# Routing three batches into one pool and one into another, with the choice of experts moved within the attention schedule

## The chip, the cores and the metric

The kernel runs on one core of a Trainium2 chip. Its engines are TensorE (PE; its weight loads are PEld), VectorE (DVE), ScalarE (ACT), GpSimd (POOL) and SyncE (SP, which only issues DMAs). The metric is the device time of one execution in microseconds; the figure for a kernel is the median of its runs. A profile is one execution, recorded by the hardware profiler.

## The reference

```python
x = x + cross_attention(layernorm(x), ctx, ctx)   # 4 batches x 512 tokens x 128, 16 heads of 8, 77 keys
xf = layernorm(x).reshape(2048, 128)
sel = sigmoid(xf @ expert_sel.T)                  # 64 experts
sel_val, sel_idx = top_k(sel, 4)                  # 4 experts for each token
gates = zeros((N, 64)).at[arange(N)[:, None], sel_idx].set(sel_val)
h = einsum('nd,kde->nke', xf, keys)               # every expert 128 x 128
out = einsum('nke,kev->nv', relu(h) * gates[:, :, None], values)
x = x + out
```

Only the four chosen experts of a token have a gate other than zero, so the kernel computes those alone.

## The kernel before

**Attention** goes over the four batches in a loop, `for n in range(B)`. Period n holds the scores, exponentials and attends of batch n on TensorE and ScalarE (`scores`, `exps`, `attend`: ten of each, over key tiles `v`), the first scores of batch n + 1 for their maxima (`scores_for_max`, `maxima`: eight steps `u`), and what closes batch n - 1: normalisation, projection, residual, the second layer norm (`norm2_stats` on DVE, `rstd2` on POOL, `norm2` on ScalarE), its transposition and the logits of the 64 experts (`turn_xn2`, `logits` on TensorE, `exp_logits` on ScalarE). `shift_rows(n)` is the first instruction of period n on TensorE. Each engine's order is written out by hand, and every engine works through its own list in order; semaphores join them.

**Routing.** `choose(n)` (DVE) takes the four largest weights of a token and their numbers, builds the one-hot `OH` and its sum, the mask. `count(n)` (TensorE) counts the mask's ones by triangular matmuls; DVE's `route_copy`, `route_counts`, `route_tiles`, `route_places`, `route_products`, `route_sums` and `route_slots` turn the counts into one slot number per token and choice. Batch n is routed two periods after its attention, so batch 0 in period 2, batch 1 in period 3, batch 2 after attention, batch 3 within the expert loop. The slots are sorted by expert into tiles of 128 rows. There are two pools of tiles, `GROUP = (2, 2)`: batches 0 and 1 fill tiles 0 to 95, batches 2 and 3 tiles 96 to 191. `table(i)` writes the list of the experts of a pool's tiles.

**Scatter.** POOL writes the normed rows of a batch to `sorted_rows` in DRAM by 16 indirect DMAs (`scatter`, 128 rows each), in one list with `rstd1`, `rstd2`, `add_bo`, `spread_keys` and `spread_values`, which prepare attention. `take_slots(n)` waits for batch n's slots.

**Experts.** 48 chunks of four tiles: SP loads a chunk's rows (`load_rows`), TensorE turns them (`turn_rows`), multiplies by the keys (`times_keys`, L1459) and the values (`times_values`, L1471); ScalarE copies the turned rows and the expert's keys, DVE does the relu (`relu_hidden`) and copies the product out (`copy_out`), SP stores it to `result_rows`. SP loads nothing before `scattered[0]` has counted all scatters of the first pool; before the first chunk of the second pool it waits for `scattered[1]`.

**Return.** POOL gathers the results of each of 16 tiles of tokens by four indirect DMAs (L641), batch by batch. Before a batch's first gather it waits for the stores of the first `FULL[n]` tiles, rounded up to chunks: 20, 24, 44 and 48 chunks for batches 0 to 3. DVE then sums a tile's four rows with their gates into one of two buffers (`ot`, L1210), and SP stores that to the output; a buffer is used again when its store has landed (`o_out`).

```python
FULL = [TILE0[i] + ((u + 1) * T * P * TOPK - NE) // P + NE for i, u in zip(POOL, UNIT)]
chunks = min(-(-FULL[n] // CH), TILE0[grp + 1] // CH)
```

Of the kernel before, what the change touches and what calls it, by code (L numbers as in the profile page):

```python
# [47 lines left out]
GROUP = (2, 2)  # L48
# [7 lines left out]
UNIT = [n - FIRST[i] for n, i in enumerate(POOL)]  # L56
FULL = [TILE0[i] + ((u + 1) * T * P * TOPK - NE) // P + NE for i, u in zip(POOL, UNIT)]
# [9 lines left out]
def block_kernel(nc, x, ctx_in, tau, fside, Wq, bq, Wk, bk, Wv, bv, Wo, bo, esel, keys, values, out, xs, ys):  # L67
# [3 lines left out]
    with ExitStack() as stack:  # L71
# [44 lines left out]
        iota_e = sb("iota_e", [P, NE])  # L116
# [34 lines left out]
        xn2T = aT  # L151
# [6 lines left out]
        tidf = sb("tidf", [P, T, 8])  # L158
# [5 lines left out]
        rt = [sb(f"rt{u}", [P, CNT]) for u in range(max(GROUP))]  # L164
        cum = sb("cum", [P, NE])
# [7 lines left out]
        sbase = [sb(f"sbase{u}", [P, NE]) for u in range(max(GROUP))]  # L173
# [4 lines left out]
        slotf = sb("slotf", [P, T * TOPK])  # L178
        slots = sb("slots", [P, NT * TOPK], I32)
        sloti = sb("sloti", [P, T * TOPK], I32)  # L180
# [25 lines left out]

        early = [pt1[:, j * CH * P:(j + 1) * CH * P] for j in (NU - 2, NU - 1)]
# [24 lines left out]
        cnts = [psO, psA[:, 0], psA[:, 2], psA[:, 3]]  # L232
        tabs = [psA[0:1, 1], psA[0:1, 2]]
        turned = [psM] * (B - 1) + [psA[:, 3]]
        lgs = [psM] * (B - 1) + [psA[:, 2]]
# [116 lines left out]
        ej_done = sem("ej_done")  # L352
        ejT_ps = sem("ejT_ps")
# [102 lines left out]
        def _(pool):  # L456
# [152 lines left out]
            spread_keys(2, 0)  # L609
            rstd2(0)  # L610
            add_bo(2)
            rstd1(3)
# [3 lines left out]
            rstd2(1)  # L616
# [30 lines left out]
        def _(act):  # L647
# [42 lines left out]
            def copy_stack(n, k):  # L690

                act.wait_ge(isd0_set, 2)
                for gi in range(NG):
# [3 lines left out]
            def copy_shifts(n, k):  # L697

                act.wait_ge(mT_ps, n + 1)
                for gi in range(NG):  # L700
# [15 lines left out]
            def copy_xn2T(n):  # L716
                act.wait_ge(xn2T_ps, n + 1)
                a.copy(xn2T[:], turned[n][:, 0:L]).then_inc(xn2T_sb, 1)
# [15 lines left out]
            copy_stack(0, 0)  # L734
            norm1(1)
            for n in range(B):
# [16 lines left out]
                if n:  # L753
                    copy_xn2T(n - 1)
                exps(n, k, 7, 9)
                if n + 2 < B:
                    norm1(n + 2)
                if n:
# [773 lines left out]
```

## Time and profile before

| | |
|---|---|
| median of 3 runs | 319.27 us (319.08 to 320.41) |
| profiled execution: time, span | 318.2 us, 316.5 us |
| instructions in the profile | 5992 |
| granted TensorE clock, mean of the span | 0.832 |
| busy: PE, PEld, DVE, ACT, POOL | 228.2, 206.7, 198.7, 133.6, 171.1 us |

The span runs from the first to the last instruction of the profiled execution; its own time is 1.7 us longer. A timeline gives instructions of one engine in order of time, those of a kind that follow each other merged; what stands in brackets is the idle time before an instruction and what ended it. The chain of waits is followed back from the last instruction, or from the end of a window, to what released each step. A granted clock of 1.00 is 2.4 GHz, 0.50 is 1.2 GHz. L12 is line 12 of the kernel.

### The profile page before, as it was taken

To read this page: it belongs to the slowest core of one execution; us is meant where nothing else is said; L and a number is where in the kernel's file an instruction comes from. 1 tells how busy PE (TensorE), PEld (TensorE's weight loads), DVE (VectorE), ACT (ScalarE), POOL (GpSimd) and SP (SyncE) were. 2 spreads that over 40 slices of the span, in tenths; PEclk is the share of its full clock that TensorE was granted. 3 is DMA by queue.
4 is the path that set the end of the run, shared out by engine and by line. 5 is a ranking of instruction groups with operands and counts; after the bars stand their busy time and mean duration, and the time that the engine had idled before them with its cause. 6 is when DMAs were issued, how large, how long until landed. Compare 5 with 4: busy or idle time off the path is not lost.

```text
span 316.5 us, 5992 instructions
## 1 busy us (share of the span) xinstructions
PE 228.2 (72%) x1645; PEld 206.7 (65%) x1646; DVE 198.7 (63%) x518; ACT 133.6 (42%) x370; POOL 171.1 (54%) x253
## 2 busy tenths in 40 slices
PE   0799799799698699722497889999999999400000
PEld 0456389599497599612496889999999999300000
DVE  7889327555988785497059656566666566777421
ACT  1432555685674434121335445656565656000000
POOL 6679203164054877647773774006777710777770
PEclk9976579999899956955579999999999999855555
DMA  5999999990000101101735688787988884533220
GB/s 150 330 405 344 291 291 298 405 366 7 0 1 19 50 33 47 54 9 57 223 122 191 197 264 290 220 265 236 294 273 284 281 283 179 177 92 87 79 67 17
DMA packets 35488, 57.59 MB, mean 182 GB/s; under 512 B 5531, under 2 KB 10895, under 8 KB 35471
## 3 DMA queue, kind: packets, MB, share of 16 engines
q1 hardware_dynamic: 30511, 48.83, 47.3%
q0 software_dynamic: 4096, 8.40, 8.9%
q10 hardware_dynamic: 864, 0.16, 0.3%
q8 instruction: 8, 0.13, 0.2%
q14 instruction: 9, 0.07, 0.1%
HBM read 26.96 MB, written 30.41 MB: 181 GB/s over the span
## 4 chain that ended last, share of the span: by engine, by line
PE 51%; DVE 14%; POOL 12%; DMA 9%; issue 7%; ACT 3%; SPq 2%; POOLq 0%; ACTq 0%; DVEq 0%
PE psO L1320 11%; PE psB L1459 10%; POOL qs L641 9%; PE psA L1449 5%; PE psO L1471 5%; DMA PT<-sorted_rows 4%; PE psM L1471 4%; PE psA L1277 3%; PE psB L1300 2%; POOL sorted_rows L541 2%; DVE mx L858 2%; DMA result_rows<-PT 2%; PE psA L1263 2%; DMA PT<-in_L_xcond_Wo_dram 2%; DVE PT L1168 1%
## 5 line engine op out<-in xcount | busy, mean ns | idle before, releaser
L541 POOL DMA_INDIRECT sorted_rows<-xn_sb,slots x64 | 64.3, 1004 | 26.1 <-issue 18.6
L1161 DVE TENSOR_SCALAR PT<-psB 128x512 f32<-128x512 f32 x48 | 33.1, 690 | 32.6 <-PE psB L1459 32.1
L1459 PE MATMUL psB<-PT 128*128 128x128 f32 x384 | 53.0, 282 | 0.7 <-ACT PT L773 0.7
L768 ACT COPY PT<-psA 128x512 f32<-128x512 f32 x48 | 28.1, 585 | 57.6 <-PE psA L1449 57.6
L1459 PEld LDWEIGHTS psB<-PT 128*128 128x128 f32 x384 | 48.5, 198 | 1.2 <-ACT PT L768 1.1
L1320 PEld LDWEIGHTS psO<-Vb,PT 128*128 128x128 f32 x320 | 45.3, 211 | 3.4 <-DVE a_sb L878 1.2
L641 POOL DMA_INDIRECT PT<-result_rows,slots x32 | 30.3, 946 | 30.2 <-DMA result_rows<-PT 21.1
L1320 PE MATMUL psO<-Vb,PT 128*128 128x72 f32 x320 | 43.8, 290 | 0.7 <-DVE a_sb L878 0.7
L641 POOL DMA_INDIRECT qs<-result_rows,slots x32 | 30.5, 954 | 23.0 <-DMA result_rows<-PT 13.5
L773 ACT COPY PT<-keys_sb 128x128 f32 x192 | 42.9, 299 | 0.0
L1449 PE MATMUL psA<-ident,PT 128*128 128x128 f32 x192 | 30.2, 283 | 10.2 <-DMA PT<-sorted_rows 10.2
L858 DVE TENSOR_REDUCE mx<-psA 128x8 f32<-128x616 f32 x32 | 24.9, 795 | 18.5 <-PE psA L1277 18.4
L1449 PEld LDWEIGHTS psA<-ident,PT 128*128 128x128 f32 x192 | 23.4, 147 | 10.9 <-issue 9.2
L707 ACT ACTIVATE PT<-psB 128x512 f32<-128x512 f32 x40 | 23.1, 597 | 16.6 <-PE psB L1300 10.7
L1471 PE MATMUL psO<-vals_sb,PT 128*128 x192 | 26.3, 281 | 1.6 <-DVE PT L1161 1.6
L1471 PE MATMUL psM<-vals_sb,PT 128*128 x192 | 25.6, 276 | 1.5 <-DVE PT L1161 1.5
L500 POOL TENSOR_TENSOR Ks<-K,hmask 128x308 fp32r<-128x308 f32 x16 | 11.5, 751 | 27.0 <-PE psB L1304 22.4
L1471 PEld LDWEIGHTS psO<-vals_sb,PT 128*128 128x128 f32 x192 | 24.2, 198 | 1.8 <-issue 1.8
L1471 PEld LDWEIGHTS psM<-vals_sb,PT 128*128 128x128 f32 x192 | 23.4, 192 | 1.9 <-issue 1.9
L513 POOL TENSOR_TENSOR rs<-ve,mhalf 128x4 f32<-128x4 f32 x8 | 8.2, 1026 | 29.1 <-DVE ve L830 29.1
L1168 DVE COPY PT<-psO 128x512 f32<-128x512 f32 x24 | 16.6, 690 | 8.3 <-PE psO L1471 4.9
L1168 DVE COPY PT<-psM 128x512 f32<-128x512 f32 x24 | 16.6, 690 | 8.3 <-DMA result_rows<-PT 4.6
(199 smaller groups left out, 353.8 us busy)
## 6 DMA issues: line engine op xcount, KB each, us to landing
sorted_rows<-zero SPq DMA_DIRECT2D x48, 256.0 KB, 5.0
PT<-sorted_rows SPq DMA_DIRECT2D x48, 256.0 KB, 3.8
result_rows<-PT SPq DMA_DIRECT2D x48, 256.0 KB
sorted_rows<-xn_sb,slots POOLq DMA_INDIRECT x64, 2.2
out_dram<-xn SPq DMA_DIRECT2D x16, 64.0 KB, 1.7
x_sb<-in_x_dram SPq DMA_DIRECT2D x1, 768.0 KB, 6.8
PT<-result_rows,slots POOLq DMA_INDIRECT x32, 3.8
qs<-result_rows,slots POOLq DMA_INDIRECT x32, 2.6
```

The source lines that it names most:

```text
L541: g.indirect_dma_start(out=xs[:, :], out_offset=bass.IndirectOffsetOnAxis(ap=slots[:, j:j + 1], axis=0), in_=xn2_sb[:, j // TOPK, :], in_o ...
L641: g.indirect_dma_start(out=gb[j // TOPK][:, j % TOPK, :], out_offset=None, in_=ys[0:chunks * CH * P, :], in_offset=bass.IndirectOffsetOnAx ...
L707: a.activation(PT[0][:, v, :], psB[v % 2][:], ACT.Exp, scale=SCALE).then_inc(exp_done, 1)
L768: a.copy(xT[k], psA[:, k, :]).then_inc(g_xT_sb, 1)
L773: ins = a.copy(ke[k][:, j * P:(j + 1) * P], keys_sb[:, bass.ds(es[j], 1), :].rearrange("p a d -> p (a d)"))
L858: v.tensor_reduce(mx[k][:, t, 8 * p:8 * p + 8].rearrange("p (a h) -> p a h", a=2), psA[:, 2 * p:2 * p + 2, 0:R].rearrange("p a (h s) -> p ...
L1161: v.tensor_scalar(hT[k], psB[k][:], 0.0, None, ALU.max).then_inc(g_h_sb, 1)
L1168: v.tensor_copy(yb[k], (psO, psM)[k][:]).then_inc(g_y_sb, 1)
L1320: ins = t_.matmul(psO[:, t * OC:(t + 1) * OC], PT[0][:, v, t * P:(t + 1) * P], Vb[n % 2][:, v, :], start=(j == 0 and t == 0), stop=(j == U ...
L1449: ins = t_.transpose(psA[:, k % 2, j * P:(j + 1) * P], xg[k][:, j, :], ident[:])
L1459: ins = t_.matmul(psB[k][:, j * P:(j + 1) * P], ke[k][:, j * P:(j + 1) * P], xT[k][:, j * P:(j + 1) * P], start=True, stop=True)
L1471: ins = t_.matmul((psO, psM)[k][:, j * D:(j + 1) * D], hT[k][:, j * P:(j + 1) * P], vals_sb[:, bass.ds(es[j], 1), :].rearrange("p a d -> p ...
```

## The change

`GROUP` becomes `(3, 1)`: batches 0 to 2 fill tiles 0 to 111 (28 chunks), batch 3 fills tiles 112 to 191. By the same formulas batch 2's gathers wait for 28 chunks. Batch 0 is chosen at the end of period 1 (`choose(0)`) and routed from the head of period 2 (`one_hot(0)` and on); batch 1 is chosen and routed at the head of period 3. Batch 2's second norm, transposition, logits, choice and route, and all of batch 3's, come after attention and before the first chunk; DVE's expert loop holds no routing any more. `choose` is split into `choose`, `one_hot` and `keep_gates`; `iota_e` and `tidf` are bf16. Third members of a pool need a running base per expert (`ebase`, two instructions more for a joining batch). The sums write integers, so one cast goes. The count of batch 0 goes to another bank. At the head of a period ScalarE copies shifted rows in halves, with the query's copy between, and TensorE stacks the next queries before it projects the last batch. The diff, cut to its core:

```diff
-GROUP = (2, 2)
+GROUP = (3, 1)
...
+JOINED = [sum(u > 0 for u in UNIT[:n]) for n in range(B + 1)]
...
-        iota_e = sb("iota_e", [P, NE])
+        iota_e = sb("iota_e", [P, NE], BF16)
...
-        tidf = sb("tidf", [P, T, 8])
+        tidf = sb("tidf", [P, T, 8], BF16)
...
-        cnts = [psO, psA[:, 0], psA[:, 2], psA[:, 3]]
+        cnts = [psA[:, 0], psA[:, 0], psA[:, 0], psA[:, 3]]
...
@@ POOL
             spread_keys(2, 0)
+            rstd1(3)
+            add_bo(2)
             rstd2(0)
-            add_bo(2)
-            rstd1(3)
             spread_values(2)
             spread_keys(3, 1)
-            rstd2(1)
             add_bo(3)
             spread_values(3)
             take_slots(0)
-            scatter(11)
-
+            scatter(4)
+            rstd2(1)
+            scatter(12)
+
+            take_slots(1)
+            scatter(4)
             rstd2(2)
+            scatter(7)
+            rstd2(3)
             scatter(5)
-            take_slots(1)
-            scatter(8)
-
-            rstd2(3)
-            scatter(8)
             for n in range(2, B):
                 take_slots(n)
                 scatter(len(scatters))
@@ ScalarE
-                copy_shifts(n, k)
+                copy_shifts(n, k, 0)
+                if more:
+                    copy_q(n + 1)
+                copy_shifts(n, k, 1)
                 if n:
                     copy_aT(n - 1)
                 if more:
-                    copy_q(n + 1)
+                    copy_stack(n + 1, 1 - k, 0, 2)
                 exps(n, k, 0, 2)
                 if more:
-                    copy_stack(n + 1, 1 - k)
-                exps(n, k, 2, 5)
-                if n:
+                    copy_stack(n + 1, 1 - k, 2, NG)
+                late = 2 * (n == 2)
+                exps(n, k, 2, 4 + late)
+                if 0 < n < B - 1:
                     norm2(n - 1)
-                exps(n, k, 5, 7)
-                if n:
+                exps(n, k, 4 + late, 6 + late)
+                if 0 < n < B - 1:
                     copy_xn2T(n - 1)
...
-            copy_aT(B - 1)
-            norm2(B - 1)
-            copy_xn2T(B - 1)
-            exp_logits(B - 1)
+            norm2(2)
+            copy_aT(3)
+            copy_xn2T(2)
+            exp_logits(2)
+            norm2(3)
+            copy_xn2T(3)
+            exp_logits(3)
@@ DVE, the order from period 0 on (the loop over n goes)
+            norm1_stats(2)
+            low_q(1)
+            maxima(1, 1, 0, 4)
+            normalise(0, 0)
+            norm1_stats(3)
+            maxima(1, 1, 4, 2 * T)
+            split_max(1, 1)
+
+            normalise(0, 1)
+            low_q(2)
+            residual(0)
+            norm2_stats(0)
+            maxima(2, 0, 0, 4)
+            normalise(1, 0)
+            maxima(2, 0, 4, 6)
+            choose(0)
+            maxima(2, 0, 6, 2 * T)
+            split_max(2, 0)
+
+            one_hot(0)
+            normalise(1, 1)
+            route_copy(0)
+            route_counts(0)
+            low_q(3)
+            route_tiles(0)
+            route_bases(0)
+            route_places(0)
+            route_products(0, 0)
+            route_products(0, 1)
+            maxima(3, 1, 0, 1)
+            route_sums(0, 0)
+            route_sums(0, 1)
+            maxima(3, 1, 1, 2)
+            route_slots(0)
+            residual(1)
+            norm2_stats(1)
+            maxima(3, 1, 2, 5)
+            normalise(2, 0)
+            keep_gates(0)
+            maxima(3, 1, 5, 2 * T)
+            split_max(3, 1)
+
+            choose(1)
+            one_hot(1)
+            normalise(2, 1)
+            route_copy(1)
...
+            route_number(1)
+            normalise(3, 0)
+            residual(2)
+            norm2_stats(2)
+            keep_gates(1)
+            normalise(3, 1)
+            residual(3)
+            norm2_stats(3)
+            choose(2)
+            one_hot(2)
+            keep_gates(2)
+            route_copy(2)
...
+            route_number(2)
+            table(0)
+            choose(3)
+            one_hot(3)
...
+            route_number(3)
+            table(1)
@@ TensorE
-                if n:
-                    turn_a(n - 1)
+                if n >= 2:
+                    count(n - 2)
                 if more:
                     project_q(n + 1)
-                if n >= 2 and more:
-                    count(n - 2)
+                if n:
+                    turn_a(n - 1)
                 scores(n, k, 0, 2)
-                if n:
-                    project_out(n - 1)
...
                 if more:
                     stack_q(n + 1, 1 - k)
+                if n:
+                    project_out(n - 1)
                 scores(n, k, 2, 3)
                 attend(n, 0)
+                turn = 4 if n == 2 else 2
                 for u in range(2 * T):
                     if more:
                         scores_for_max(n + 1, 1 - k, u)
                     if 3 + u < NU:
                         scores(n, k, 3 + u, 4 + u)
+                    if 0 < n < B - 1 and u == turn:
+                        turn_xn2(n - 1)
+                    if 0 < n < B - 1 and u == turn + 1:
+                        logits(n - 1)
...
-                    if n and u == 3:
-                        turn_xn2(n - 1)
-                    if n and u == 5:
-                        logits(n - 1)
...
             turn_a(B - 1)
+            turn_xn2(B - 2)
             project_out(B - 1)
+            logits(B - 2)
             count(B - 2)
             turn_xn2(B - 1)
             logits(B - 1)
+            turn_table(0)
+            count(B - 1)
+            turn_table(1)
...
                 step((0, m), 16 * ((m + 1) // UN + 1))
-                if m == 1:
-                    count(B - 1)
-                if m == UN:
-                    turn_table(1)
```

## Rows read from the trace of the kernel before

**Rows 1.** Chain of waits, 126 to 158 us: start us, us, what.

```profile
148.69 2.23 DMA sorted_rows<-xn_sb,slots
...
150.94 2.71 DMA PT<-sorted_rows
...
153.79 1.10 PE psA L1449 x4
```

**Rows 2.** Timeline of POOL: start us, us, engine line op out<-in xcount [idle before <-releaser].

```profile
98.78 1.23 POOL L541 DMA_INDIRECT sorted_rows<-xn_sb,slots  x1 [3.14 <-DVE slots L1036]
...
138.06 1.04 POOL L513 TENSOR_TENSOR rs<-ve,mhalf 128x4 f32<-128x4 f32 x1 [4.52 <-DVE ve L830]
139.18 0.20 POOL L515 TENSOR_TENSOR nm<-nmean,rs 128x4 f32<-128x4 f32 x1
...
149.96 0.95 POOL L541 DMA_INDIRECT sorted_rows<-xn_sb,slots  x1 [0.30 <-issue]
...
168.88 1.14 POOL L541 DMA_INDIRECT sorted_rows<-xn_sb,slots  x1 [0.31 <-issue]
```

**Rows 3.** Chain of waits, 255 to 317 us.

```profile
265.56 2.02 DMA result_rows<-PT
...
268.34 0.94 POOL qs L641
...
307.37 2.55 DMA qs<-result_rows,slots
...
309.94 0.36 DVE xn L1210
```

**Rows 4.** Timeline of DVE, from the last chunk on.

```profile
272.25 0.69 DVE L1168 COPY PT<-psM 128x512 f32<-128x512 f32 x1 [0.44 <-PE psM L1471]
272.86 0.34 DVE L1210 SCALAR_TENSOR_TENSOR xn<-PT,gates,x_sb 128x128 f32<-128x128 f32 x1
...
295.14 0.35 DVE L1210 SCALAR_TENSOR_TENSOR xn<-qs,gates,x_sb 128x128 f32<-128x128 f32 x1 [0.89 <-DMA out_dram<-xn]
```

**Rows 5.** Timeline of PE in the expert loop, products with the values.

```profile
164.27 1.06 PE L1471 MATMUL psM<-vals_sb,PT 128*128 x8
...
185.31 1.06 PE L1471 MATMUL psO<-vals_sb,PT 128*128 x8
...
187.53 1.06 PE L1471 MATMUL psM<-vals_sb,PT 128*128 x8
```

**Rows 6.** Timeline of DVE in attention: one-hot, residual and statistics, route.

```profile
82.05 1.23 DVE L917 TENSOR_TENSOR OH<-iota_e,tidf 128x1024 bf16<-128x1024 f32 x1
83.31 0.43 DVE L922 TENSOR_TENSOR OH<-OH 128x512 bf16<-128x512 bf16 x1
...
87.73 0.69 DVE L887 TENSOR_TENSOR x_sb<-psM,x_sb 128x512 f32<-128x512 f32 x1 [0.40 <-PE psM L1338]
...
89.93 0.16 DVE L830 TENSOR_SCALAR ve<-mv 128x4 f32<-128x4 f32 x1
...
114.30 0.22 DVE L940 TENSOR_TENSOR cum<-rt 128x64 f32<-128x64 f32 x1
...
122.01 0.18 DVE L1036 TENSOR_TENSOR slots<-srow,sloti 128x16 int32<-128x16 int32 x1
```

**Rows 7.** Timeline of PE: first instruction of periods 2 and 3, last attends.

```profile
79.03 0.39 PE L1286 MATMUL psM<-identb,negm 128*128 128x128 bf16 x4
...
105.69 0.39 PE L1286 MATMUL psM<-identb,negm 128*128 128x128 bf16 x4
...
126.83 3.69 PE L1320 MATMUL psO<-Vb,PT 128*128 128x72 f32 x32
```

**Rows 8.** Timeline of ACT: the second norm of batch 3.

```profile
139.42 1.65 ACT L659 ACTIVATE xn_sb<-x_sb,nm,rs 128x128 f32<-128x128 f32 x4 [6.72 <-POOL nm L515]
```

**Rows 9.** Two stretches: us, busy (x) of PE, PEld, DVE, ACT, POOL, then PEclk, DMA, GB/s.

```profile
83.98:87.40 3.42, 3.28 (x19) 3.02 (x19) 2.92 (x12) 1.18 (x3) 0.00 (x0) 0.50 0.00 0
111.28:124.92 13.64, 13.64 (x63) 12.87 (x61) 10.71 (x43) 5.79 (x12) 10.27 (x10) 0.50 0.12 40
```

More of the change, by code:

```diff
@@ L172, in block_kernel @@
         excl = sb("excl", [P, NE])
-        sbase = [sb(f"sbase{u}", [P, NE]) for u in range(max(GROUP))]
+        sbase = sb("sbase", [P, NE])
+        ebase = sb("ebase", [P, NE])
         thr = sb("thr", [P, NE])
@@ L717, in copy_xn2T @@
                 act.wait_ge(xn2T_ps, n + 1)
-                a.copy(xn2T[:], turned[n][:, 0:L]).then_inc(xn2T_sb, 1)
+                a.copy(xn2Ts[n], turned[n][:, 0:L]).then_inc(xn2T_sb, 1)
             def exp_logits(n):
@@ L911, in choose, with one_hot @@
                 dve.wait_ge(idx_done, n + 1)
-                v.tensor_copy(tidf[:], tidx[:]).then_inc(tidf_done, 1)
+                with nc.allow_low_precision(reason="expert numbers below 64: exact"):
+                    v.tensor_copy(tidf[:], tidx[:]).then_inc(tidf_done, 1)
+            def one_hot(n):
                 dve.wait_ge(tidf_done, n + 1)
@@ L1004, in route_products @@
                 dve.wait_ge(pos_done, n + 1)
[L1005 to L1018 removed]
+                if n:
+                    dve.wait_ge(slotf_done, 2 * n - 1 + h)
@@ new lines, in route_products, with route_sums @@
+                v.tensor_tensor(prods[n][h], OH[:, t0:t0 + T // 2],
+                                pos[:, t0:t0 + T // 2].rearrange("p t e -> p t () e").broadcast_to([P, T // 2, TOPK, NE]),
+                                ALU.mult).then_inc(prod_done, 1)
+            def route_sums(n, h):
+                dve.wait_ge(prod_done, 2 * n + h + 1)
+                if n:
+                    dve.wait_ge(slots_done, n)
+                with nc.allow_low_precision(reason="one slot number and zeros: exact"):
+                    v.tensor_reduce(sloti[:, h * 8:h * 8 + 8], prods[n][h].rearrange("p t k e -> p (t k) e"),
@@ L1109, in _ @@
             values(3)
-            for n in range(B):
-                k = n % 2
-                more = n + 1 < B
-                late = n >= 2
-                if n:
-                    normalise(n - 1, 1)
-                if n + 2 < B:
-                    norm1_stats(n + 2)
-                if late:
-                    choose(n - 2)
-                if more:
-                    low_q(n + 1)
-                if late:
-                    route_copy(n - 2)
-                if late and more:
-                    route_counts(n - 2)
-                    route_tiles(n - 2)
-                if n:
-                    residual(n - 1)
-                    norm2_stats(n - 1)
-                if late and not more:
-                    route(n - 2)
-                if more:
-                    maxima(n + 1, 1 - k, 0, 1)
-                    if late:
-                        route_places(n - 2)
-                    maxima(n + 1, 1 - k, 1, 2)
-                    if late:
-                        route_products(n - 2)
-                    maxima(n + 1, 1 - k, 2, 3)
-                    if late:
-                        route_sums(n - 2)
-                    maxima(n + 1, 1 - k, 3, 4)
-                    if late:
-                        route_slots(n - 2)
-                normalise(n, 0)
-                if more:
-                    maxima(n + 1, 1 - k, 4, 2 * T)
-                    split_max(n + 1, 1 - k)
@@ L1149, in _ @@
-            normalise(B - 1, 1)
-            table(0)
-            choose(B - 2)
-            residual(B - 1)
-            norm2_stats(B - 1)
-            route_copy(B - 2)
-            route(B - 2)
-            choose(B - 1)
+            norm1_stats(2)
[8 more added lines that the diff above has]
+            residual(0)
@@ L1404, in _ @@
                     turn_xn1(n + 1)
+                if n >= 2:
+                    count(n - 2)
+                if more:
+                    project_q(n + 1)
                 if n:
                     turn_a(n - 1)
+                scores(n, k, 0, 2)
                 if more:
-                    project_q(n + 1)
-                if n >= 2 and more:
-                    count(n - 2)
-                scores(n, k, 0, 2)
+                    stack_q(n + 1, 1 - k)
                 if n:
                     project_out(n - 1)
-                if n >= 2 and not more:
-                    count(n - 2)
-                if more:
-                    stack_q(n + 1, 1 - k)
                 scores(n, k, 2, 3)
                 attend(n, 0)
+                turn = 4 if n == 2 else 2
                 for u in range(2 * T):
```

197 lines of the change are left out of this document (102 added, 95 removed).

## The prediction

> **What bounds the kernel now.** I read the chain of waits first, at its two ends, then each engine's timeline there, and last the busy table with the granted clock. The kernel has three stages, and no engine bounds all of them. Attention runs until 130.5 us; the experts run until about 272; then POOL and DVE bring the results home until 316.5.
>
> The joint between attention and experts is POOL's. SP loads no row before all scatters of the first pool have landed; the last one leaves POOL at 148.69, lands after 2.23, the load takes 2.71 more, and TensorE turns its first chunk at 153.79 [rows 1]. So 5.10 us lie between the last scatter's start and the experts' start, and the scatters are paced by POOL: 15 steps from 149.96 to 168.88, 1.261 us each [rows 2].
>
> The end is POOL's too. The store of chunk 44, issued at 265.56, lands after 2.02 and lets batch 2's gathers start at 268.34; batch 3's follow them without a gap, the last one starts at 307.37, lands after 2.55, and the last tile is summed from 309.94 [rows 3]. 32 gathers stand behind chunk 44, though the experts end 4.6 us after it.
>
> **The change, part by part.** Times are on the clock of the profiled execution (318.2 us, span 316.5); the median of the runs shown is 319.27, so 1.1 is added at the end.
>
> *The tail.* With pools of three and one, batch 2 lies in the first 28 chunks, so its 16 gathers go beside the experts. Before, the first gather that waited for chunk 44 started 2.78 us after that chunk's store was issued [rows 3]; the last chunk is copied out at 272.94 [rows 4], so batch 3's gathers start at 275.7. The last of them starts 15 x 1.259 = 18.9 later (31 steps from 268.34 to 307.37) and lands at 297.2: 12.7 earlier than now. But something else is late next: DVE sums a tile into one of two output buffers and waits for that buffer's store. From 272.86 to 295.14 it took 12 tiles, 1.857 us each [rows 4], with all their gathers long landed. At that pace tile 15 starts at 272.86 + 15 x 1.857 = 300.7, not at 309.94. The tail gives 9.2, not 12.7.
>
> *The expert loop.* Routing batch 3 now stands inside it, on DVE, and TensorE waits. Chunk 1's product starts at 164.27, chunk 8's at 185.31: 21.0 us for seven steps, against 2.22 for a step from there (187.53) [rows 5], or 15.6. After the change DVE has finished batch 3's route before the first chunk. That gives back 5.5, and 0.4 for the count that stood between chunks 0 and 1: 5.9. Together the two ends give **15.1**.
>
> *The start of the experts.* SP now waits for 48 scatters, batch 2's among them. If batch 2's first scatter starts at S, TensorE starts at S + 18.92 + 5.10. So the time is 318.2 + (S + 24.0 - 153.8) - 15.1 = S + 173.3, and **the change breaks even at S = 144.9**. What is left is to find S, batch 2's slot numbers plus 0.3 (the gap of two scatters, [rows 2]).
>
> *Periods 0 and 1.* Layer-norm statistics of batch 3 move from the head of period 1 into period 0, ahead of four maxima that DVE reads out back to back. The block costs 1.6 us (87.73 to 90.09, less the residual of 0.7 at its start [rows 6]), and TensorE waits for those maxima: +1.3. In period 1 the stacked queries go ahead of the output projection and bring the head forward by 0.6, but batch 0's second norm is now turned two steps earlier, while the projection before it is later: about 1.9 of waiting. I put period 2's start at 79.0 [rows 7] + 1.3 + 1.4 = **81.7**.
>
> *Period 2.* DVE's order from its start: one-hot 2.0 (from 82.05: the comparison 1.23, two sums of 0.43 and 0.3 [rows 6]), normalise 0.8, wait for the count, copy, counts, low query part, tiles, bases, places, products: to +8.0; maximum 0 when TensorE gives it, +9.3; sums, a maximum, slot numbers: +12.9. These are estimates from DVE's timeline. That is 94.6 for batch 0, whose first scatter goes at 98.78 now [rows 2]. But POOL now issues four scatters before the reciprocal deviation of batch 1: 5.3 (0.3, a first one of 1.23, and three more at 1.26) and 1.3 for that (rs from 138.06, nm to 139.38 [rows 2]), 0.3 between, then ScalarE's norm 1.65 [rows 8]: batch 1's rows are ready at +21.6. TensorE reaches their transposition at +16.7, since DVE does residual and statistics (87.73 to 90.09, 2.4 [rows 6]) and maximum 2 before its buffer is free. It waits **4.9 us**, with scores, attends and the period's end queued behind. Then transposes, scores, the copy, the logits and five attends: +29.8, against 26.7 now (79.03 to 105.69 [rows 7]). Period 3 starts at 111.5; 1.0 for the clock, below: 112.5.
>
> *Period 3.* Choosing batch 1 and its one-hot stand ahead of the normalisation; they take as long as now, and the first attend comes some 6.6 us in. Transposition and logits of batch 2 are out of this period. At the full clock the rest is ten attends of 0.9 (four take 3.69 from 126.83 [rows 7]), 2.4 for the scores between them and 0.5 for the normalisation, which stands behind the route: the end at 112.5 + 18.5. But the clock falls in this head today: at the lower level (1.2 of 2.4 GHz, granted 0.50) from 111.28 to 124.92, with the engine busy throughout; in period 2 the same fall lasted from 83.98 to 87.40 [rows 9]. Before the first TensorE waited for a mask and then had little but attends; before the second it waited likewise, then had count, scores and projection. The new head has its long idle first and that dense work after, so the short spell is nearer: 1.0 here, and 1.0 after the wait in period 2. The end comes at **132.0** (130.5 now [rows 7]). Bounds: 0, and 8 to 9 for a spell that lasts to the end.
>
> *After attention.* Here the change pays most. Today batch 2's logits stand in period 3 and its choice begins as attention ends. Now all of it follows: normalise 0.9; ScalarE is held by the norm of batch 2, which waits for POOL behind four scatters of batch 1, until +3.5 with its next copy; projection, copy, logits, exponential to +6.7; residual and statistics 2.4 hidden in part, choice 2.1, one-hot 2.0: +11.3; count and copy +12.7; and the route itself 8.1: from 114.30 to 122.19 it took 7.9 [rows 6], less the cast of 0.2 that goes, plus two instructions of 0.2. Slots at +20.8, so S = 132.0 + 20.8 + 0.3 = **153.1**. By then POOL is done with batch 1 (its slots at 125.3, 16 scatters and two deviations, 23.7: 149.0). Batch 3's route, 12 us, hides behind the 24 us in which batch 2 is scattered and loaded; without that cover it would cost those 12.
>
> Edits at nothing: four zeroing DMAs move ahead of the experts' weights on SP, which are needed only when the experts start; the new waits of `choose` and `count` are on work that DVE has already done in its own order; the maxima cover the routing of batch 0 as today.
>
> *The one-hot in bf16.* Its comparison, 1024 elements with fp32 operands, takes 1.23; the sum of 512 elements all in bf16 takes 0.43 [rows 6], so 0.7 would be the other end. I keep 1.23. The Trainium skill ("VectorE: DVE Perf Modes", section "What auto-detection actually checks") says that two results a cycle need every tensor in 16 bits with a step of one; the expert number is broadcast along the innermost dimension, a step of zero, so by that rule this edit gains nothing. By the other end S comes 1.6 earlier, for three one-hots on its path.
>
> Sum: 153.1 + 173.3 = 326.4, and 1.1: **327.5 us**. The experts start at 177.1, 23.3 later, for 15.1 given back.
>
> **Rivals.** *POOL stays fed (faster).* If slot numbers come before POOL asks for them, 48 scatters run without a gap from 94.9: 47 x 1.261 + 3 x 1.5 for deviations + 5.1, the experts start at 163.8, and the time is 319.3 + 10.0 - 15.1 = 314.2. It decides at S = 143.3 (0.5% faster). For it: batch 0's slots come earlier, and POOL idles 4.52 us today before its deviation at 138.06 [rows 2]. Against it: it needs attention to end by 122, and batch 1's slots cannot come before period 3 runs; POOL would wait there from 117 to 125. Without any of the waits that I added (1.9, 4.9, 2.0 for the clock, 1.6 for the one-hot) the time is 317.
>
> *The clock stays low (slower still).* If the spell lasts 13.6 us or to the end of period 3, as its 13.6 now, the end comes 4 to 8 later: 331 to 335.
>
> *The tail gain is not had.* The change would not do what it says if gathers beside the experts slowed their loads: up to 9.2 back, 336. Against it: 32 gathers run from about 215 to 255 today, and the steps keep their 2.22.
>
> **How the numbers follow.** My forecast, with waits of a microsecond or two more or less, has 0.58; the low clock 0.17; the lost tail 0.04; attention with few of the added waits (317.7 to 321) 0.10; POOL fed or nearly 0.11. About 0.5%, 1.6 us, is what a measurement of this kernel can tell from no change. So faster 0.11, same 0.10, slower 0.79. The range leaves out half of POOL fed and the top of the low clock and lost tail: 317 to 334.
>
> **What would show it.** Right: POOL's 48th scatter starts near 172, the experts near 177, TensorE waits some 5 us in period 2 for batch 1's transposition, steps of 2.22 from chunk 2 on, 16 gathers after the last chunk, and a last tile that waits for an output store and not for a gather. Wrong: slots of batch 2 before 145, or an end of attention before 125; then the sum turns over.

## The result: 2.3% slower, and the profile after

The changed kernel takes 326.76 us (325.28 to 327.19) against 319.17 (317.05 to 320.41) beside it: a ratio of 1.0232, 95% interval [1.0199, 1.0266]. The forecast was 327.5 in a range of 317 to 334. The profiled execution took 327.14 us, its span is 325.4. Period 0 begins 1.64 us later in it than in the execution of before (34.79 against 33.15 us); it begins between 33.4 and 35.8 in the other kernels below, one of them the kernel before but for its output buffers (35.36). So I take these 1.64 off where I compare.

| | forecast | measured |
|---|---|---|
| period 2 starts | 81.7 | 82.38 (80.74 without the 1.64) |
| slots of batch 0, after that | 12.9 | 14.7 |
| TensorE waits for batch 1's normed rows | 4.9 | 4.25 |
| period 2, with its clock | 30.8 | 34.1 |
| period 3 to the last attend | 19.5 | 19.3 |
| slots of batch 2, after that | 20.8 | 19.6 |
| S, first scatter of batch 2 | 153.1 | 155.72 (154.1) |
| experts start | 177.1 | 180.46 (178.8) |
| expert loop, against before | -5.9 | -5.38 |
| its end to the last tile, against before | -9.2 | -9.52 |
| last tile to the end of the span | 0 | -2.9 |

TensorE's timeline (start, us, engine, line, operation, idle time and what ended it) has the marks: periods 2 and 3, the wait in period 2, the end of attention, the first chunk.

```profile
82.38 0.39 PE L1335 MATMUL psM<-identb,negm 128*128 128x128 bf16 x4
...
105.46 1.11 PE L1293 MATMUL psM<-ident,xn_sb 128*128 128x128 f32 x4 [4.25 <-ACT xn_sb L662]
...
116.52 0.39 PE L1335 MATMUL psM<-identb,negm 128*128 128x128 bf16 x4
...
136.72 0.66 PE L1375 MATMUL psO<-ident,a_sb 128*128 128x128 f32 x4 [0.91 <-DVE a_sb L889]
...
180.46 1.94 PE L1505 MATMUL psA<-ident,PT 128*128 128x128 f32 x8 [17.45 <-DMA PT<-sorted_rows]
```

The last of these answers to the 153.79 of [rows 1]: TensorE is ready at 163.0 and stands for 17.45 us. The chain of waits from 92 to 110 us tells where the 4.25 us of period 2 come from: slot numbers, four scatters, then the deviation that ScalarE and TensorE need.

```profile
96.87 0.19 DVE slots L1068
...
97.35 1.23 POOL sorted_rows L544
...
101.42 0.96 POOL sorted_rows L544
...
102.40 1.06 POOL rs L516
...
103.52 0.22 POOL nm L518
...
103.76 1.65 ACT xn_sb L662 x4
...
105.46 1.11 PE psM L1293 x4
```

POOL's timeline has the first scatters of batches 1 and 2, the last of batch 2, and the last gather, to be read against [rows 2]: POOL now idles 9.48 and 3.45 us for the slot numbers of batches 1 and 2. Before, the first scatters of both followed the last of the batch ahead (at 122.48 and 148.69) without a wait, at 123.75 and 149.96.

```profile
129.09 0.96 POOL L544 DMA_INDIRECT sorted_rows<-xn_sb,slots  x1 [9.48 <-DVE slots L1068]
...
155.72 0.95 POOL L544 DMA_INDIRECT sorted_rows<-xn_sb,slots  x1 [3.45 <-DVE slots L1068]
...
175.39 0.96 POOL L544 DMA_INDIRECT sorted_rows<-xn_sb,slots  x1 [0.30 <-issue]
...
317.46 0.95 POOL L644 DMA_INDIRECT qs<-result_rows,slots  x1 [0.31 <-issue]
```

DVE's timeline at the end answers to [rows 4]: tiles now wait for the store of their output buffer, not for a gather.

```profile
316.61 0.35 DVE L1257 SCALAR_TENSOR_TENSOR xn<-qs,gates,x_sb 128x128 f32<-128x128 f32 x1 [0.94 <-DMA out_dram<-xn]
...
320.28 0.35 DVE L1257 SCALAR_TENSOR_TENSOR xn<-qs,gates,x_sb 128x128 f32<-128x128 f32 x1 [0.69 <-DMA out_dram<-xn]
...
321.71 0.35 DVE L1257 SCALAR_TENSOR_TENSOR xn<-qs,gates,x_sb 128x128 f32<-128x128 f32 x1
```

So: 25.0 us lost before the experts, 5.38 won in their loop, 9.52 behind it, 2.9 at the very end, and 1.64 of the execution: 8.9, as the spans say.

### The profile page after: what moved, and what is told of

Its sections match the earlier page's. It is cut to its first block, busy times and chain, and to the rows that moved or that the text cites. A ratio compares the mean times of both kernels' runs of the same rounds, so it can differ in the third digit from the quotient of the medians.

```text
span 325.4 us, 6015 instructions
## 1 busy us (share of the span) xinstructions
PE 225.9 (69%) x1645; PEld 203.8 (63%) x1646; DVE 198.5 (61%) x518; ACT 133.7 (41%) x370; POOL 171.4 (53%) x253
## 4 chain that ended last, share of the span: by engine, by line
PE 57%; DVE 19%; DMA 8%; POOL 7%; issue 5%; ACT 2%; SPq 1%; DVEq 0%; ACTq 0%; POOLq 0%
PE psB L1515 14%; PE psO L1367 7%; PE psA L1505 7%; PE psO L1527 7%; PE psM L1527 7%; POOL sorted_rows L544 6%; DMA out_dram<-xn 4%; DVE xn L1257 4%; DVE mx L869 3%; DMA PT<-in_L_xcond_Wo_dram 2%; PE psA L1326 2%; PE psA L1312 2%; PE psB L1349 1%; DVE OH L934 1%; PE psM L1387 1%
## 5 line engine op out<-in xcount | busy, mean ns | idle before, releaser
L544 POOL DMA_INDIRECT sorted_rows<-xn_sb,slots x64 | 63.4, 990 | 41.8 <-DVE slots L1068 23.7
L1367 PEld LDWEIGHTS psO<-Vb,PT 128*128 128x128 f32 x320 | 41.8, 199 | 2.6 <-DVE a_sb L889 1.2
L1367 PE MATMUL psO<-Vb,PT 128*128 128x72 f32 x320 | 41.2, 278 | 0.4 <-DVE a_sb L889 0.4
L1527 PE MATMUL psO<-vals_sb,PT 128*128 x192 | 25.8, 278 | 0.0
L1326 PE MATMUL psA<-Ks,qs 128*128 128x308 f32 x64 | 18.5, 375 | 3.9 <-DVE mx L869 3.2
```

Source lines behind the costliest of these rows:

```text
L544: g.indirect_dma_start(out=xs[:, :], out_offset=bass.IndirectOffsetOnAxis(ap=slots[:, j:j + 1], axis=0), in_=xn2_sb[:, j // TOPK, :], in_o ...
L1326: ins = t_.matmul(psA[:, gi, 0:R], qs[k][:, gi, t * P:(t + 1) * P], Ks[k][:, gi, 0:R], start=True, stop=True)
L1367: ins = t_.matmul(psO[:, t * OC:(t + 1) * OC], PT[0][:, v, t * P:(t + 1) * P], Vb[n % 2][:, v, :], start=(j == 0 and t == 0), stop=(j == U ...
L1527: ins = t_.matmul((psO, psM)[k][:, j * D:(j + 1) * D], hT[k][:, j * P:(j + 1) * P], vals_sb[:, bass.ds(es[j], 1), :].rearrange("p a d -> p ...
```

## Experiments

Ratios are to the kernel before, timed beside each kernel; the changed kernel has 1.0232.

### Is the price at the start that of batch 2's scatters, and the gain at the end that of the pools?

First, the pools alone put back, in the new order (the first pool's table is written as attention ends):

```diff
-GROUP = (3, 1)
+GROUP = (2, 2)
+            table(0)            # DVE, and turn_table(0) on TensorE: behind normalise(3, 1)
-            table(0)            # behind route_number(2)
+            route_far(3)
```

> The changed kernel with pools of two and two batches, as before, and its new order kept (batch 3 routed before the first chunk; the first pool's table written as attention ends). My theory: the loss at the start is the wait for batch 2's scatters and the gain at the end is the shorter queue of gathers, both from the pools alone. The experts then start as DVE and TensorE finish batch 3's route, near 164 (180.5 in the changed kernel, -16.5), the expert loop keeps about 113, and the tail is that of the kernel before, 37.7 (+9.5): 319.5 to 320. Rival: the order alone has made attention and routing late; then the start stays above 175 and the time is 330 or more.

Measured: 1.0063 [1.0034, 1.0091]. TensorE's timeline and DVE's last tile:

```profile
164.31 0.48 PE L1427 MATMUL psA<-ident,ej 96*1 96x96 f32 x2 [3.81 <-DVE ej L1005]
164.72 1.97 PE L1506 MATMUL psA<-ident,PT 128*128 128x128 f32 x8
```

```profile
314.42 0.35 DVE L1258 SCALAR_TENSOR_TENSOR xn<-qs,gates,x_sb 128x128 f32<-128x128 f32 x1 [3.45 <-DMA qs<-result_rows,slots]
```

The experts start right behind batch 3's table. Their loop takes 111.97 us (TensorE ends at 276.69), so the shorter loop is the order's gain and not the pools'. From there to the last tile it is 37.73, to the hundredth what it was before the change. The experts start 15.7 us earlier than in the changed kernel's profile, although period 2 is 3 us longer here (37.1 against 34.1, a longer spell of the low clock, below). Counted from the start of period 3 it is 19.2 (44.8 against 63.9), and 18.4 against the kernel with four output buffers (63.2, below), whose spell is as long. From the experts' end to the end of the span, two and two take 44.3 us and three and one 31.9. So the pools of three and one cost 18 to 19 us at the start and give 12.4 back at the end.

Second, the scatters of batch 2 left out (the rows of batch 2 keep zeros, so its share of the experts is missing):

```diff
-            sp.wait_ge(scattered[0], 16 * TG[0] * TOPK)
+            sp.wait_ge(scattered[0], 16 * 2 * T * TOPK)
                 take_slots(n)
+                if n == 2:
+                    scatters.clear()
```

> The changed kernel without the 16 scatters of batch 2 (their rows stay zero, so the output of batch 2 is not the reference's); everything else stays. My theory: the experts start 17 us earlier, when TensorE has nothing else to wait for (near 163.5), and expert loop and tail keep their lengths: 309.5. Rival: TensorE or SP is held by something beside these scatters, or the tail moves less than the start because POOL's later scatters and gathers collide; then 313 to 320.

Measured: 0.973 [0.9671, 0.979], or 310.6.

```profile
159.21 0.43 PE L1428 MATMUL psA<-ident,ej 80*1 80x80 f32 x2 [1.97 <-DVE lecmp L995]
159.57 1.97 PE L1507 MATMUL psA<-ident,PT 128*128 128x128 f32 x8
```

Period 1 begins 4.2 us earlier in this execution than in the changed kernel's (55.31 against 59.46), so the start lies at 163.7 on that clock: 16.7 earlier, and the time follows by 16. Period 2 is 3.3 us longer here, as in the kernel above; counted from the start of period 3 (115.64) the experts start 20.0 earlier. TensorE now waits for batch 3's table and not for rows, and loop and tail keep their lengths (112.7 and 28.05).

### Who makes the wait in period 2, and what does it cost?

One scatter instead of four ahead of the deviation:

```diff
             take_slots(0)
-            scatter(4)
+            scatter(1)
             rstd2(1)
-            scatter(12)
+            scatter(15)
```

> The changed kernel (326.8 us) with one edit: POOL issues one scatter of batch 0 instead of four before the reciprocal deviation of batch 1. My theory: TensorE's wait of 4.25 us for batch 1's normed rows in period 2 is made by POOL's queue. The deviation then starts about 99.8 instead of 102.4 (the statistics are ready at 99.8), the wait shrinks by 2.6 to about 1.7, period 3 and the experts' start come 2.6 earlier, and about 324.2 is left (323 if the low clock after the wait goes too). Rival: DVE's and POOL's work after it sets period 3 anyway, and the gap reappears before slot numbers of batch 1 or 2: no change, 326.8.

Measured: 1.0099 [1.0062, 1.0136], 4.2 us below the changed kernel. TensorE:

```profile
102.52 1.05 PE L1293 MATMUL psM<-ident,xn_sb 128*128 128x128 f32 x4 [1.69 <-ACT xn_sb L662]
...
111.53 0.39 PE L1335 MATMUL psM<-identb,negm 128*128 128x128 bf16 x4
```

The wait shrinks by 2.56, as the queue predicts, and S comes at 150.80. But period 2 is shorter by 4.6 (29.5 against 34.1): the other two go with the clock, which is at 0.50 for some 4 us here (102 to 106) and for 10 in the changed kernel (103 to 113). To take that alone, 24 transposes of a constant fill the wait in the next kernel, and the rows come as late as before:

```diff
                     if 0 < n < B - 1 and u == turn:
+                        if n == 2:
+                            pe.wait_ge(x1_done, 2)
+                            for _ in range(24):
+                                t_.transpose(psM[:, 0:P], ident[:], ident[:])
                         turn_xn2(n - 1)
```

> The changed kernel with 24 transposes of a constant on TensorE in period 2, in the place where it waits 4.25 us for batch 1's normed rows; they write a bank that is overwritten right after, so nothing else changes. My theory: the lower clock after that wait (0.50 from 105 to 112 in one execution, to 126 in three others of the same period) follows from TensorE standing idle. With the engine busy the clock stays at 1.00, period 2 takes 31 to 32 us instead of 34.1 to 37.1, and 323 to 325 is left. Rival: the low spell comes from something else than the idle time; the clock falls all the same, and the transposes at the lower clock outlast the wait: 327 to 329.

Measured: 1.0135 [1.0037, 1.0233]. The interval reaches the changed kernel's ratio, so the gain in time is not clear of the noise; the rows show what became of the clock. TensorE's timeline, and the stretches of 104 to 126 us (us, PE busy, PEclk, DMA share, GB/s):

```profile
101.90 2.78 PE L1482 MATMUL psM<-ident 128*128 128x128 f32 x24
106.32 0.66 PE L1293 MATMUL psM<-ident,xn_sb 128*128 128x128 f32 x4 [1.64 <-ACT xn_sb L662]
```

```profile
104.00:112.00 8.00, 6.10 (x49) 1.00 0.12 41
112.00:120.00 8.00, 5.19 (x41) 0.85 0.14 49
120.00:126.00 6.00, 6.00 (x46) 0.91 0.04 14
```

The same stretches of the changed kernel:

```profile
104.00:112.00 8.00, 6.54 (x27) 0.50 0.16 51
112.00:120.00 8.00, 5.28 (x46) 0.92 0.12 41
120.00:126.00 6.00, 5.84 (x39) 0.72 0.03 11
```

And of the kernel with four output buffers (below), whose attention is the changed kernel's, instruction for instruction:

```profile
104.00:112.00 8.00, 5.95 (x26) 0.50 0.13 43
112.00:120.00 8.00, 8.00 (x37) 0.50 0.15 51
120.00:126.00 6.00, 5.56 (x29) 0.50 0.03 9
```

With the engine kept at work the clock stays at 1.00 behind the wait, and period 2 takes 30.9. Without, after a wait of 4.25 to 4.27 us, it is at 0.50 (1.2 GHz) in every profiled execution; but that of the changed kernel has it back by 113, some 10 us after its fall, and the other three of this order (four buffers, pools of two and two, no scatters of batch 2) only after 20 to 24 us, though the engine is busy nearly throughout. Their period 2 takes 37.1, 37.1 and 37.4. What decides between the two lengths stays open.

### The one-hot of batch 0

It took 2.31 us in the changed kernel, those of batches 1 and 2 1.22, while POOL worked on batch 3's bias and values. These are moved behind and between the scatters:

```diff
-            add_bo(3)
-            spread_values(3)
             take_slots(0)
             scatter(4)
             rstd2(1)
-            scatter(12)
+            scatter(6)
+            spread_values(3)
+            scatter(6)
+            add_bo(3)
```

> The changed kernel with one edit: POOL prepares the values of batch 3 and adds the bias to its input between and after the scatters of batch 0, not at the head of period 2. My theory: the one-hot comparison of batch 0 took 2.31 us, against 1.22 for those of batches 1 and 2, because POOL ran elementwise work beside it. It comes back to 1.22, the slot numbers of batch 0 and all that follows 1.1 earlier: 325.7. Rival: the comparison is slow for another reason, or the values come late for the attends of batch 3: 326.8 to 328.

Measured: 1.0174 [1.0072, 1.0276]. The interval holds the changed kernel's ratio, so a gain in time is not shown; the rows show the comparison. POOL and DVE in the changed kernel:

```profile
82.19 1.27 POOL L534 TENSOR_TENSOR x_sb<-x_sb,bo_bc 128x512 f32<-128x512 f32 x1
83.42 1.28 POOL L564 TENSOR_TENSOR Vb<-vt,vmask 128x64 f32<-128x64 f32 x1
...
86.10 0.29 POOL L564 TENSOR_TENSOR Vb<-vt,vmask 128x64 f32<-128x64 f32 x1
```

```profile
82.24 2.31 DVE L934 TENSOR_TENSOR OH<-iota_e,tidf 128x1024 bf16<-128x1024 bf16 x1
```

and DVE and POOL in this kernel:

```profile
82.17 1.21 DVE L935 TENSOR_TENSOR OH<-iota_e,tidf 128x1024 bf16<-128x1024 bf16 x1
...
119.65 1.16 DVE L962 TENSOR_TENSOR cum<-rt 128x64 f32<-128x64 f32 x1
```

```profile
119.44 1.28 POOL L534 TENSOR_TENSOR x_sb<-x_sb,bo_bc 128x512 f32<-128x512 f32 x1
```

The comparison is back to 1.21, and the first scatter goes at 95.35, 2.0 earlier. The contention moved with POOL's work: a sum of 64 elements, 0.23 us in the changed kernel, takes 1.16 here and ends when POOL's addition ends. In both kernels the later of the two waits for the end of the other. The Trainium skill ("SBUF — State Buffer", section "Who interferes with whom") calls the ports that the two share an exclusive lock; these rows agree. The 2.0 us did not reach S in this execution (155.79): its low spell in period 2 lasted 20 us, to 120.

### Does the output buffer set the end?

Four buffers instead of two, in the changed kernel and in the one before:

```diff
-        ot = [xn1[:, k, :] for k in range(2)]
+        ot = [xn1[:, k, :] for k in range(4)]
-                if t >= 2:
-                    dve.wait_ge(o_out[t % 2], 16 * (t // 2))
+                if t >= 4:
+                    dve.wait_ge(o_out[t % 4], 16 * (t // 4))
```

> The changed kernel with four output buffers instead of two. My theory: after the change the last tiles wait for the store of the buffer that they use again, 1.84 us a tile; with four buffers the end is set by the last gather, which starts at 317.5 and lands 2.5 later, so the last tile starts at 320.0 instead of 321.7: 325.1. Rival: the gathers pace the last tiles already and the buffers cost nothing: 326.8.

> The kernel before with four output buffers instead of two. My theory: there the last tiles wait 3.3 to 3.5 us for their gathers and not for a buffer, so it gains nothing: ratio 1.000. Rival: the buffers cost time in both kernels; then 1 to 2 us less, ratio 0.995.

Measured: 1.0207 [1.0167, 1.0246] and 0.9992 [0.9937, 1.0046]. In the changed kernel with four buffers the last tile waits for its gather again:

```profile
320.36 0.35 DVE L1257 SCALAR_TENSOR_TENSOR xn<-qs,gates,x_sb 128x128 f32<-128x128 f32 x1 [3.34 <-DMA qs<-result_rows,slots]
```

The last tile comes 25.8 us after the last product, not 28.2. But the span ends 5.1 after that tile, not 3.7, and the time is the same within the intervals. My 1.7 were not had.

At the program's end each engine's queue has an operation called DRAIN. POOL's is long, and it is what comes last. Here are POOL's and SP's in the kernel before, in the changed kernel and in that with four buffers (line, queue, operation, duration in ns three times, then the start twice):

```profile
L71 POOLq DRAIN  x1: 22970/22970/22970, 293.3 to 293.3; - x1
L71 SPq DRAIN  x1: 13/13/13, 313.4 to 313.4; - x1
```

```profile
L72 POOLq DRAIN  x1: 19017/19017/19017, 306.0 to 306.0; - x1
L72 SPq DRAIN  x1: 13/13/13, 325.2 to 325.2; - x1
```

```profile
L72 POOLq DRAIN  x1: 18873/18873/18873, 306.4 to 306.4; - x1
L72 SPq DRAIN  x1: 13/13/13, 323.8 to 323.8; - x1
```

POOL's ends at 316.3, 325.0 and 325.3, each within 0.4 us of the end of the span. SP, which has then seen the output stores land, is ready 2.9 us before that in the first kernel, 0.2 after it in the second and 1.5 before it in the third. So the stores set the end of the changed kernel by 0.2 us, and four buffers can give no more: counted from the last gather's start, the end comes 7.9 to 8.0 us later in the kernels of three and one with two buffers and 7.7 to 7.8 in those with four (10.4 in the one without batch 2's scatters). With pools of two and two it is 9.1, whichever the buffers. There POOL's DRAIN ends 8.9 us after the last gather's start, with three and one 7.5 to 7.6, and 10.1 without batch 2's scatters; why these differ no row shows.

### Can three and one win?

Batch 2's residual, norm, logits and choice within period 3, with one scatter ahead of batch 1's deviation, the late values and the four buffers from above, batch 2's deviation ahead of batch 1's scatters, and batch 1 chosen before the last maxima of period 2:

```diff
             route_places(1)
+            residual(2)
+            norm2_stats(2)
             route_far(1)
             route_number(1)
             normalise(3, 0)
-            residual(2)
-            norm2_stats(2)
             keep_gates(1)
+            choose(2)
             normalise(3, 1)
```

> The changed kernel (pools of three and one) with its late steps put right: one scatter before the deviation of batch 1, that of batch 2 ahead of batch 1's scatters; batch 3's values later; batch 1 chosen before the last two maxima of period 2; batch 2's residual, norm, logits and choice within period 3; four output buffers. My theory: S is set by POOL alone then. Slots of batch 1 near 124, 16 scatters and a deviation behind them, S near 146 (155.7 in the changed kernel), the experts' start near 170, and 315 to 317 in all. Rival: batch 2's norm and logits within period 3 lengthen attention by what they save after it, and S stays above 150: 320 to 322.

Measured: 1.0229 [1.0152, 1.0306]: the rival, and more than it gave. Period 3's timeline on TensorE and its stretch:

```profile
125.67 1.98 PE L1365 MATMUL psO<-Vb,PT 128*128 128x72 f32 x8 [3.94 <-DVE a_sb L886]
```

```profile
126.00:140.00 14.00, 13.00 (x58) 0.50 0.15 52
```

The sixth attend waits 3.94 us for a normalisation that stands on DVE behind batch 1's route and now behind batch 2's residual too. One addition of that route takes 1.99 us instead of 0.43, beside POOL's addition of batch 3's bias. Then the clock falls and stays down. Attention ends 27.1 after the start of period 3 instead of 19.3, and S comes at 154.67. So the next two kernels leave period 3 as it is and shorten what lies ahead of it: the single scatter, the late values, the four buffers, 8 and 12 transposes at the two waits of period 2, and

```diff
-            maxima(3, 1, 5, 2 * T)
+            maxima(3, 1, 5, 6)
+            choose(1)
+            maxima(3, 1, 6, 2 * T)
             split_max(3, 1)
-            choose(1)
```

> The changed kernel (pools of three and one) with the edits together that shorten what lies before S and leave period 3 in the changed kernel's order: one scatter before the deviation of batch 1, batch 3's values later, batch 1 chosen before the last two maxima of period 2, 20 transposes of a constant where TensorE waits in period 2, four output buffers. My theory: slots of batch 1 near 119, attention's end near 126, S near 145.5 by batch 2's slots (attention's end + 19.6), the experts' start near 170 and 313 to 315 in all: S at the break-even point of my prediction, and the two microseconds of the output buffers and some of the closing below the kernel before. Rival: the gains overlap, or the clock falls elsewhere (as when batch 2's norm stood in period 3), and S stays above 150: 319 to 322.

> The same kernel with pools of two and two, and batch 3 routed before the first chunk. My theory: the pools of three and one trade the wait for 16 scatters and their landing at the start against 16 gathers at the end, about even once attention ends early; with two and two the experts start when batch 3's route is done, near 155, the tail is 37.7, and 312 to 314 is left: the same as with three and one within 0.5%. Rival: the grouping itself is worth several microseconds either way, and the two differ by more than 3.

Measured: 1.0004 [0.9965, 1.0042] with three and one, 0.9883 [0.9829, 0.9936] with two and two. Period 2 takes 26.5, attention ends at 126.1, at the full clock. But S is 150.12, not 145.5, since a wait has taken the place of the one removed:

```profile
131.02 1.11 PE L1295 MATMUL psA<-ident,xn_sb 128*128 128x128 f32 x4 [3.30 <-ACT xn_sb L663]
```

Batch 2's deviation stands on POOL behind four scatters of batch 1, from 127.96. And the two groupings differ by 1.2%, not by under 0.5%. Both kernels again with that one step earlier:

```diff
-            add_bo(3)
             take_slots(1)
-            scatter(4)
+            scatter(2)
             rstd2(2)
-            scatter(7)
+            add_bo(3)
+            scatter(6)
             rstd2(3)
-            scatter(5)
+            scatter(8)
```

> The version with the late steps and pools of three and one (S at 150.1, 0.04% from the kernel before), with POOL's queue changed once more: the deviation of batch 2 after two scatters of batch 1 instead of four, the bias of batch 3 behind it. My theory: TensorE waited 3.3 us after attention for batch 2's normed rows, ScalarE and TensorE stood free, and POOL's deviation was the last to come; it comes about 3 earlier, so does batch 2's choice, S is near 147 and 316 is left, 1% faster than the kernel before. Rival: POOL then ends batch 1's scatters last, and S stays at 149 or more: 318 to 319.

> The same edit of POOL's queue in the version with pools of two and two. My theory: batch 3's route, which sets the experts' start there, follows batch 2's choice, so the start comes 3 us earlier here too (from 156.9 to about 154) and 311.5 is left, 2.2% faster than the kernel before; the distance to three and one stays 4 to 5 us. Rival: batch 1's scatters set the start there (their last one ends near 147, and 5 us of landing and load follow, 152): still 311.5 to 312, or, if DVE's order keeps batch 3 where it is, 314.5.

Measured: 0.9884 [0.9843, 0.9925] and 0.9676 [0.9635, 0.9717], medians of 316.23 and 309.53 us: both faster than the kernel before, by 1.2% and 3.2%. With three and one POOL never waits for slots once it has begun to scatter; its longest idle time from there to the last scatter is 1.25 us at 97.83, for statistics. Batch 2's first scatter is the second row:

```profile
144.87 0.95 POOL L544 DMA_INDIRECT sorted_rows<-xn_sb,slots  x1 [0.30 <-issue]
146.12 0.96 POOL L544 DMA_INDIRECT sorted_rows<-xn_sb,slots  x1 [0.30 <-issue]
```

S is 146.12, the experts start at 171.08. With two and two they start at 152.20, behind batch 3's table. The step was worth 2.1% there, more than the 1% that I expected: the start came 4.7 earlier (156.91 before the step), since batch 3's route sets it and batch 3's deviation moved forward too (138.48 to 134.15); the loop was 1.5 shorter, within what it varies by (111.3 to 113.1 in these kernels).

## Why the prediction was right, and where it was not

**The break-even** held in its form: the time follows S, and where batch 2's scatters fall away, 16 us go. S was forecast 153.1 and came at 154.1 on the forecast's clock; S to the experts was 24.7 against 24.0. Its place was some 3 us too early. The version with the late steps has S at 150.12, or 148.3 with the later start of its period 0 (1.85) taken off, and is as fast as the kernel before; by S + 173.3 this would be so at 144.9. Most of the difference is the closing, below.

**Periods 0 and 1.** Period 1 begins 1.4 later by the table's clock, as forecast (1.3). Period 1 itself lost 0.3 and not 1.4: TensorE waited 0.76 us for batch 0's normed rows, not 1.9.

**Period 2.** The wait is where I put it and as long (4.25 for 4.9), through the queue that I named; with one scatter ahead of the deviation it falls to 1.69. The slots came 1.8 later than forecast: 1.1 is the one-hot beside POOL's work, which I had put at its undisturbed 1.23. The failed term is the clock's: 1.0 for the low spell, where the profiled execution lost about 3 (34.1, against 30.9 with the engine kept at work) and three others of this order about 6. My bounds allowed it for period 3; it came in period 2.

**Period 3** took 19.3 (19.5), with a short spell at its head as forecast. **After attention**, slots came 19.6 later, 1.2 sooner than the sum of its steps.

**The one-hot in bf16** gains nothing: 1.22 against the 1.23 of [rows 6]. That is the rule of the Trainium skill that I weighed ("VectorE: DVE Perf Modes", section "What auto-detection actually checks"), and the trace agrees.

**The expert loop** gave 5.38 (5.9), though the loop varies by 1.8 between the kernels. The pools of two and two in the new order have as short a loop, so it is the order, with the routing ahead of the loop, and not the pools.

**The tail.** To the last tile -9.52 (-9.2), at 1.84 us a tile by the output stores, as I said. The step that failed is the next one: I let the end of the span move with the last tile, with nothing between them. Before the change the end hung on POOL's DRAIN, 2.9 us after SP was done with the stores; after it the two end within 0.2 us of each other. From the experts' end to the end of the span the change gives 12.4. Of these 11.2 are the last gather's earlier start (12.7 by my step with gathers alone), and the rest is the DRAIN, which ends 1.3 us sooner after that gather; why it does stays open. Cutting 12.7 to 9.2 was the error, of 2.9 in the sum. One reading was wrong too: of the twelve tiles whose gathers I called long landed, the last came only some 0.4 us after its own (an estimate: the gather from 292.18 and the 2.55 that the last one took).

So the sum came out to within a microsecond by luck: period 2 (+3.3 on its forecast, some 2 of it the clock's) and the closing (-2.9) offset each other.

**The rivals.** POOL stays fed is what the last kernel with three and one made: S = 146.1, 316.2 us where I gave 314.2 for that case. It needed six edits that the change did not have. Its S is 4.8 later than that case had it (144.6 on the forecast's clock, against 163.8 - 24.0), since batch 3's values and bias and a wait for statistics stand between POOL's scatters; the shorter end took most of that back (31.1 us from the experts' end, where the forecast's sum leaves 35.1). The low clock came in part, in period 2. The lost tail did not come: the loop kept its steps of 2.22 beside the gathers, but for a few of 2.3 to 2.6. What I did not see is that the grouping loses in each order: against two and two it costs 1.7% in the changed kernel, 1.2% in the version with the late steps and 2.1% in the last. The experts then start 18 to 19 us later, behind 16 more scatters at 1.26 us, and the shorter queue of gathers gives back 12.4 to 13.4.

## What to carry to other kernels

When a wait for slot numbers, scatters or any serial queue is widened to cover more work, count the whole extra queue into the start, and take from the end only what the queue there shrinks. Short dependent steps on a queue engine (here a deviation of 1.3 us) belong ahead of its bulk work: three scatters in front of one of them cost 4 us, 2.6 of it the wait; the rest goes with a longer spell of the low clock on the engine that waited. The pools of two and two with the late steps put right run in 309.53 us, which was to be had from the change's order without its pools.

## What the runs showed of the hardware that I had not expected

- The granted clock after one and the same wait (4.25 to 4.27 us) differs between executions of the same instructions in period 2: 0.50 for some 10 us in one, for 20 to 24 in three, with TensorE busy 8.00 of 8.00 us within. Transposes of a constant, 0.116 us each, hold it at 1.00.
- Elementwise operations with two inputs on DVE and on POOL held each other up where they met: DVE's 0.23 us became 1.16 and its 1.22 became 2.31, and POOL's 0.29 became 1.28.
- POOL's DRAIN at the program's end takes 18.8 to 23.1 us in these kernels and ends 7.5 to 10.1 us after the start of the last gather. It holds the end of the span, or misses it by 0.2 us: 6.6 us behind the last tile with pools of two and two, 3.7 with three and one (5.4 without batch 2's scatters), 5.1 to 5.3 with three and one and four buffers.
